# Gated cross-attention and a mixture of experts on one core: the experts' up weights split into high and low parts ahead of the expert stage

### Which function is being tuned?

```python
x = x + tanh(g_xattn) * xattn(layernorm(x), ctx)       # 16 heads of 64, w_q, w_kv, w_out, tanh(gate)
x = x + tanh(g_ffn) * ffn(layernorm(x))

def ffn(xt):                                           # 8 experts, the best 2 of each token, H = 512
    logits = xt @ gate_w.T + gate_b
    top_v, top_i = top_k(logits, 2)
    h0 = einsum('td,ehd->eth', xt, w0) + b0
    h1 = einsum('td,ehd->eth', xt, w1) + b1
    act = h0 * silu(h1)
    out_all = einsum('eth,edh->etd', act, w2) + b2
    return sum over the chosen two of softmax(top_v) * out_all
```

### Which lines change?

In turns 1 and 2 of the attention, once in each pair of heads, one of 16 chunks (one up matrix of one expert, 128x1024) is brought from DRAM, rounded by ScalarE, subtracted by GpSimd, and both parts are stored to a DRAM buffer. The expert stage loads both parts of all experts and keeps them resident; the split within each tile is gone. The resident biases give way to double buffers that are loaded for each tile, by ScalarE's queue for tiles 2 to 5 and by SyncE's for the others. The output rows `yw` have two buffers rather than four, the first gathers wait for the end of the attention, and TensorE takes the up weights at an address that depends on the tile's expert.

```diff
+CHUNKS = 2 * E
+EARLY_E, NO_OT_E = 4, 6
+BIAS_BY_ACT = 6
+def chunk_at(i, k):
+    return (i - 1) * PAIRS + k if i in (1, 2) else None
...
+        w_parts = nc.dram_tensor("w_parts_dram", [E, P, 4 * WU], F32, kind="Internal").ap()
...
+            part_raw = sb("part_raw", [P, 2, WU], F32, attn)
+            part_hi = sb("part_hi", [P, 2, WU], F32R, attn)
...
+            wu = sb("wu", [P, E, 4 * WU], F32R, moe)
+            w2 = sb("w2", [P, E, H // P, D], F32, moe)
+            b_up = sb("b_up", [P, 2, 2 * H], F32, moe)
+            b_down = sb("b_down", [P, 2, D], F32, moe)
-            we = sb("we", [P, E, WE + BE], F32, moe)
-            wu_hi = sb("wu_hi", [P, 2, 2 * WU], F32R, moe)
-            wu_lo = sb("wu_lo", [P, 2, 2 * WU], F32R, moe)
-            yw = sb("yw", [P, UNROLL, D], F32, moe)
+            yw = sb("yw", [P, 2, D], F32, moe)
...
+        def load_b_up(eng, t, e):
+            wait(eng, h0_read, t - 1)
+            eng.dma_start(b_up[:, t % 2, :], b_exp[e, 0:2 * H].broadcast_to([P, 2 * H])).then_inc(ld_b_up[t % 2], 16)
+        def load_b_down(eng, t, e):
+            wait(eng, y_read, t - 1)
+            eng.dma_start(b_down[:, t % 2, :], b_exp[e, 2 * H:].broadcast_to([P, D])).then_inc(ld_b_down[t % 2], 16)
...
+            def load_raw(n):
+                wait(sp, parts_st, 32 * (n - 1))
+                sp.dma_start(part_raw[:, n % 2, :], w_exp[n // 2][:, n % 2 * WU:(n % 2 + 1) * WU]).then_inc(ld_raw[n % 2], 16)
+            def store_parts(n):
+                at = n % 2 * 2 * WU
+                sp.wait_ge(part_hi_ok, n + 1)
+                sp.dma_start(w_parts[n // 2][:, at:at + WU], part_hi[:, n % 2, :].bitcast(F32)).then_inc(parts_st, 16)
+                sp.wait_ge(part_lo_ok, n + 1)
+                sp.dma_start(w_parts[n // 2][:, at + WU:at + 2 * WU], part_raw[:, n % 2, :]).then_inc(parts_st, 16)
...
+            sp.wait_ge(parts_st, 32 * CHUNKS)
             sp.wait_ge(pj_ready, pj_at(B - 1, PAIRS - 2, ("V", 1)) + 1)
-            for e in range(E):
-                if e == EARLY_E:
-                    sp.wait_ge(o_evac, B * PAIRS)
-                if e == NO_OT_E:
-                    sp.wait_ge(pj_ready, PJ_TAIL + QC)
-                    store_x1(B, B - 1)
-                load_expert(e)
-                if e == 2:
-                    load_res(B, B - 1)
-                expert_loaded(e)
+            load_up(0)
+            load_res(B, B - 1)
+            for e in range(1, EARLY_E):
+                load_up(e)
+            sp.wait_ge(exp_done, B * TURN_SLOTS)
+            load_up(EARLY_E)
+            sp.wait_ge(o_evac, B * PAIRS)
+            load_down(0)
+            sp.wait_ge(tok_ok, 3)
+            for t in range(2):
+                load_bias(sp, t)
+            load_down(1)
+            load_up(EARLY_E + 1)
+            for e in range(EARLY_E):
+                expert_loaded(e)
...
+            for t in range(BIAS_BY_ACT, NT):
+                load_bias(sp, t)
...
+            def part_low(n):                                   # GpSimd, after the pair's last normalise
+                pool.wait_ge(part_hi_ok, n + 1)
+                nc.gpsimd.tensor_tensor(part_raw[:, n % 2, :].bitcast(F32R), part_raw[:, n % 2, :], part_hi[:, n % 2, :].bitcast(F32),
+                                        ALU.subtract).then_inc(part_lo_ok, 1)
...
-                low_w(t + 2, t + 2)                            # GpSimd, every tile
-            pool.wait_ge(pj_ready, pj_at(B - 1, PAIRS - 2, ("V", 1)) + 1)
+            pool.wait_ge(o_evac, B * PAIRS)
...
+            def part_high(n):                                  # ScalarE, once a pair
+                act.wait_ge(ld_raw[n % 2], 16 * (n // 2) + 16)
+                nc.scalar.copy(part_hi[:, n % 2, :], part_raw[:, n % 2, :]).then_inc(part_hi_ok, 1)
...
             def high_xT(t, j):
+                act.wait_ge(experts_ok, expert(act, t) + 1)
...
-                    high_w(t + AHEAD, j + AHEAD)               # ScalarE, every tile
...
-                if e_next is not None:
-                    low_w(t + 1, j + 1, e_next)                # VectorE, every tile
...
-                wait(dve, added, t * 16 - 16 * (UNROLL - 1))
+                landed(ld_b_down, t, j, m)
+                wait(dve, added, t * 16 - 16)
...
-                pe.wait_ge(w_lo_pool if m else w_lo_dve, t + 1)
-                       lambda c: wu_hi[:, j, m * WU + c * H:m * WU + (c + 1) * H],
-                       lambda c: wu_lo[:, j, m * WU + c * H:m * WU + (c + 1) * H]).then_inc(ready, 1)
+                       lambda c: flat(wu[:, e, at + c * H:at + (c + 1) * H]),
+                       lambda c: flat(wu[:, e, at + WU + c * H:at + WU + (c + 1) * H])).then_inc(ready, 1)
```

More of the change, by code:

```diff
@@ L63 @@
 BE = 2 * H + D
-EARLY_E, NO_OT_E = 4, 5
+CHUNKS = 2 * E
+EARLY_E, NO_OT_E = 4, 6
+BIAS_BY_ACT = 6
 STEP = 3 * QC
@@ L299, in build @@
             k_lo = sb("k_lo", [P, 2, S], F32R, attn)
+            v_sb = sb("v_sb", [P, 4, QC, P], F32, attn)
+            oT = sb("oT", [P, PAIRS, S], F32, attn)
+            wo = sb("wo", [P, PAIRS, D], F32, attn)
+            prob = sb("prob", [P, 2 * SLOTS, 2, S], F32, attn)
+            probT = sb("probT", [P, 2, 2, S], F32, attn)
             nmax = sb("nmax", [P, 8, 2], F32, attn)
@@ L363, in build @@
             sem(n) for n in ("meta_step", "tile_ok", "rows_ld", "rowsT_ok", "tok_ok"))
+        ld_raw = [sem(f"ld_raw{r}") for r in range(2)]
+        part_hi_ok, part_lo_ok, parts_st = sem("part_hi_ok"), sem("part_lo_ok"), sem("parts_st")
         ld_e = [sem(f"ld_expert{e}") for e in range(E)]
+        ld_w2 = [sem(f"ld_w2_{m}") for m in range(2)]
+        ld_b_up, ld_b_down = ([sem(f"{n}{r}") for r in range(2)] for n in ("ld_b_up", "ld_b_down"))
         experts_ok = sem("experts_ok")
         idx_ok, idx_add_ok = sem("idx_ok"), sem("idx_add_ok")
-        wu_hi_ok, w_lo_dve, w_lo_pool, xT_hi_ok = (sem(n) for n in ("wu_hi_ok", "w_lo_dve", "w_lo_pool", "xT_hi_ok"))
+        xT_hi_ok = sem("xT_hi_ok")
         xg_ld = [sem(f"xg_ld{j}") for j in range(UNROLL)]
@@ L402, in expert, with load_bias @@
             return eng.value_load(at, min_val=0, max_val=E - 1)
+        def load_b_up(eng, t, e):
[4 more added lines that the diff above has]
+            eng.dma_start(b_down[:, t % 2, :], b_exp[e, 2 * H:].broadcast_to([P, D])).then_inc(ld_b_down[t % 2], 16)
+        def load_bias(eng, t):
+            e = bass.ds(expert(eng, t), 1)
+            load_b_up(eng, t, e)
+            load_b_down(eng, t, e)
         @block.sync
@@ L449, in turn @@
                             load_res(i, i - 1)
+                    n = chunk_at(i, k)
+                    if n is not None:
+                        if n:
+                            store_parts(n - 1)
+                        else:
+                            load_raw(0)
+                        if n + 1 < CHUNKS:
+                            load_raw(n + 1)
                     if k == 3 and not first:
@@ L453, in turn @@
                         store_z3(i, i - 1)
+                    if last_turn and k == 0:
+                        store_parts(CHUNKS - 1)
             turn(0, first=True)
@@ L458, in _, with load_up, load_down @@
             turn(B - 1, last_turn=True)
-            def load_expert(e):
-                sp.dma_start(we[:, e, 0:WE], w_exp[e]).then_inc(ld_e[e], 16)
-                sp.dma_start(we[:, e, WE:], b_exp[e:e + 1, :].broadcast_to([P, BE])).then_inc(ld_e[e], 16)
+            def load_up(e):
+                sp.dma_start(wu[:, e, :].bitcast(F32), w_parts[e]).then_inc(ld_e[e], 16)
+            def load_down(m):
+                at = slice(m * E // 2, (m + 1) * E // 2)
+                sp.dma_start(w2[:, at].rearrange("p e c d -> p e (c d)"),
+                             w_exp[at, :, 2 * WU:WE].rearrange("e p n -> p e n")).then_inc(ld_w2[m], 16)
             def expert_loaded(e):
-                sp.wait_ge(ld_e[e], 32)
+                sp.wait_ge(ld_e[e], 16)
+                sp.wait_ge(ld_w2[e * 2 // E], 16)
                 sp.sem_inc(experts_ok, 1)
+            sp.wait_ge(parts_st, 32 * CHUNKS)
             sp.wait_ge(pj_ready, pj_at(B - 1, PAIRS - 2, ("V", 1)) + 1)
-            for e in range(E):
-                if e == EARLY_E:
-                    sp.wait_ge(o_evac, B * PAIRS)
-                if e == NO_OT_E:
-                    sp.wait_ge(pj_ready, PJ_TAIL + QC)
-                    store_x1(B, B - 1)
-                load_expert(e)
-                if e == 2:
-                    load_res(B, B - 1)
+            load_up(0)
[13 more added lines that the diff above has]
+                expert_loaded(e)
+            sp.wait_ge(pj_ready, PJ_TAIL + QC)
+            for e in range(NO_OT_E, E):
+                load_up(e)
+            store_x1(B, B - 1)
+            for e in range(EARLY_E, E):
                 expert_loaded(e)
             store_z3(B, B - 1)
+            for t in range(BIAS_BY_ACT, NT):
+                load_bias(sp, t)
             sp.wait_ge(added, 16 * NT)
```

(86 more changed lines are left out.)

8 lines of the change are left out of this document (removed).

### What did one profiled run look like?

How to read it: one execution, slowest core, us unless ns; L and a number is a source line. 1 busy time by engine, 2 the same in 40 slices (tenths; PEclk the granted TensorE clock), 3 DMA queues, 4 the chain that set the end, 5 groups by cost and what they waited for, 6 DMA issues and landing times.

```text
span 914.5 us, 13803 instructions
## 1 busy us (share of the span) xinstructions
PE 798.7 (87%) x4494; PEld 568.0 (62%) x4495; DVE 602.5 (66%) x1017; ACT 486.0 (53%) x995; POOL 539.6 (59%) x443
## 2 busy tenths in 40 slices
PE   3799999999999999999999997888767888777783
PEld 2566666666666676756677664467545666566662
DVE  5666565656776747677555677358887676767762
ACT  4566676446566535567635555425545555555551
POOL 5754455334457424448515445546788898888883
PEclk9999999999999999999999999899998999999998
DMA  7100001000003001000000002858223222222222
GB/s 234 66 1 1 1 21 51 1 24 24 1 1 70 1 10 37 25 1 1 1 1 24 24 1 98 254 203 310 62 35 34 43 35 41 36 39 34 34 34 24
DMA packets 24107, 44.34 MB, mean 48 GB/s; under 512 B 4176, under 2 KB 18896, under 8 KB 23024
## 3 DMA queue, kind: packets, MB, share of 16 engines
q1 hardware_dynamic: 15408, 33.05, 10.6%
q0 software_dynamic: 8640, 10.53, 7.4%
HBM read 33.83 MB, written 9.73 MB: 48 GB/s over the span
## 4 chain that ended last, share of the span: by engine, by line
PE 65%; DVE 11%; issue 8%; ACT 6%; DMA 4%; POOL 4%; DVEq 0%; POOLq 0%; SPq 0%; ACTq 0%
PE proj L1284 13%; PE trans L1359 11%; PE attn_out L1348 9%; PE scores L1284 8%; PE scores L1369 8%; PE proj L1321 5%; PE attn_out L1522 5%; ACT prob L702 3%; DVE nmax L1093 2%; DMA out_x<-yw,idx_add 2%; DMA oT<-in_w_q 1%; DMA xg<-z_dram,idx 1%; PE scores L1514 1%; DVE probT L1105 1%; DVE k_lo L871 1%
## 5 line engine op out<-in xcount | busy, mean ns | idle before, releaser
L535 POOL TENSOR_TENSOR prob<-prob,rsum 128x1024 f32<-128x1024 f32 x128 | 241.9, 1894 | 277.6 <-DVE rsum L1099 276.3
L702 ACT ACTIVATE prob<-scores,nmax 128x512 f32<-128x512 f32 x256 | 174.4, 691 | 164.2 <-DVE nmax L1093 164.2
L1093 DVE TENSOR_REDUCE nmax<-scores 128x2 f32<-128x1024 f32 x128 | 150.5, 1217 | 7.3 <-PE scores L1369 6.5
L1359 PEld LDWEIGHTS trans<-ident,prob 128*128 128x128 f32 x1024 | 114.1, 142 | 59.8 <-issue 39.8
L1359 PE MATMUL trans<-ident,prob 128*128 128x128 f32 x1024 | 138.7, 278 | 9.0 <-ACT probT L710 8.0
L1105 DVE COPY probT<-trans 128x512 f32<-128x512 f32 x128 | 87.9, 686 | 56.6 <-PE trans L1359 56.2
L1348 PE MATMUL attn_out<-probT,v_sb 128*64 128x512 f32 x512 | 124.2, 605 | 0.1
L1284 PE MATMUL scores<-wu_hi,xT_hi 128*128 128x512 f32 x156 | 70.9, 455 | 51.9 <-issue 47.4
L710 ACT COPY probT<-trans 128x512 f32<-128x512 f32 x128 | 76.5, 598 | 44.4 <-PE trans L1359 44.4
L871 DVE TENSOR_TENSOR wu_lo<-we,wu_hi 128x1408 fp32r<-128x1408 f32 (+2 forms) x39 | 87.5, 2243 | 0.9 <-ACT wu_hi L803 0.6
L611 POOL DMA_INDIRECT out_x<-yw,idx_add x39 | 66.6, 1707 | 34.5 <-issue 9.2
(11 more groups left out here) (192 smaller groups left out, 1497.2 us busy)
## 6 DMA issues: line engine op xcount, KB each, us to landing
we<-in_w_exp SPq DMA_DIRECT2D x8, 1536.0 KB, 6.8
we<-in_b_exp SPq DMA_DIRECT2D x8, 640.0 KB, 8.4
z<-in_x SPq DMA_DIRECT2D x4, 512.0 KB, 5.9
ctx_raw<-in_ctxT SPq DMA_DIRECT2D x4, 512.0 KB, 5.4
x_res<-in_x SPq DMA_DIRECT2D x4, 512.0 KB, 7.5
out_x<-x_res SPq DMA_DIRECT2D x4, 512.0 KB, 3.0
z_dram<-z SPq DMA_DIRECT2D x4, 512.0 KB, 2.9
oT<-in_w_kv SPq DMA_DIRECT2D x1, 1024.0 KB, 9.4
```

Of the source, the lines that this page charges most:

```text
L535: nc.gpsimd.tensor_tensor(pv, pv, rsum[:, r, :].unsqueeze(2).broadcast_to([P, 2, S]), ALU.mult).then_inc(p_ready, 1)
L702: e = nc.scalar.activation(prob[:, g % 8, h, :], sc[:, s % 2, h, :], ACT.Exp, bias=nmax[:, g % 8, h:h + 1], scale=1.0, accum_out=ssum[:, g ...
L1093: nc.vector.tensor_reduce(nmax[:, g % 8, :], sc[:, s % 2, :, :], axis=AX.X, op=ALU.max, negate=True).then_inc(max_done, 1)
L1359: last = nc.tensor.transpose(tps[h][:, qc * P:(qc + 1) * P], prob[:, v % 2 * SLOTS + qc, h, kc * P:(kc + 1) * P], ident[:, :])
```

### How long did it take before?

| | |
|---|---|
| median of 3 timed runs | 920.92 us |
| profiled execution, its own time | 916.33 us |
| its span in the profile | 914.5 us |
| TensorE matmul busy | 798.7 us (87%) |
| VectorE busy | 602.5 us (66%) |
| GpSimd busy | 539.6 us (59%) |
| ScalarE busy | 486.0 us (53%) |
| `wu_hi` copies on ScalarE, 39 | 74.2 us, 1905 ns each |
| `wu_lo` on VectorE (39) / on GpSimd (39) | 87.5 us / 66.6 us |
| DMA over the span | 44.34 MB, mean 48 GB/s |
| chain of waits: TensorE / VectorE / issue | 65% / 11% / 8% of the span |

### What did the forecast say?

GpSimd was taken to set the expert stage's pace at 7.26 us a tile, then TensorE at 5.40 us. Gains of 45 and 4 us less costs of 5, 3 and 1 us: about 40 us less, 881 us (864 to 906).

### Faster or slower?

Change in run time: -5.0%.

The change made the kernel faster: 873.88 us as the median of 4 runs (872.96 to 875.67), against 920.39 us (916.86 to 924.68). The ratio is 0.9496, with a 95% interval from 0.9472 to 0.952, so about 46.5 us less.

The account below looks back on a forecast made before the run.

Parts of the forecast that it names:

- TensorE's idle 1.86 us in each late tile, ahead of `up0`: Expert stage: booked to issue, but read as a wait for GpSimd's `wu_lo`, ending 0.11 us after it; 1.86 of 7.26 us.
- GpSimd's index copy: Expert stage: noted as taking 1.58 us while VectorE subtracts for 2.49 us; no saving of its own was put down.
- TensorE's own work of 5.40 us a tile: Expert stage: with GpSimd below 5.7 us a tile, TensorE's own work of 5.40 us would set the pace.
- About 45 us from the waits: Expert stage: of 47.4 us of issue idle ahead of the up products, some 45 us would go.
- 4 us from the first tiles: Start of the expert stage: the first tiles, which wait for VectorE too, would give about 4 us.
- 3 us for a later start: Expert stage start: 2 MB instead of 1 MB of up weights per expert, four experts' down weights first; costs 3 us.
- 1 us for addresses and late biases: Expert stage: addresses by register and biases that land late would cost 1 us.
- The strongest way to the other side: Expert tiles: biases landing after 8.4 us keep tiles at 7.3 us or more, time 932 us; slower by over 1%: 0.07.
- 5 us for the attention: Attention: ScalarE and GpSimd have room for 16 chunks, but in fixed order; at an estimated 0.3 us each, 5 us.

### Why was the prediction right, and where its terms were off?

The prediction said 881 us (864 to 906) and faster by about 40 us; it became 873.88 us, 46.5 us faster. Two terms were mis-sized in opposite directions: the expert stage gave 10 us more than was put down, and the attention cost 8 us more. That the time came within 7 us is in part luck.

**The main cause.** The time came from the expert stage, where GpSimd had set the pace with a round of 7.26 us a tile while TensorE needed only 5.2 us. With the split of the weights left out of the tiles of the kernel before, and nothing else changed, the time fell from 921.74 to 864.5 us, and the expert stage from 354.0 to 302.6 us; in the full change it is 298.7 us.

**TensorE's idle 1.86 us in each late tile, ahead of `up0` (the product with w0), was read as a wait for GpSimd's subtraction, though the profile booked it to issue: right.** With only GpSimd's subtraction left out of the kernel before the idle time went and the kernel took 878.26 us. Lining up ends and starts of two engines found what the releaser column didn't name.

**GpSimd's index copy was seen to take 1.58 us while VectorE subtracts, but the sum gave it no term of its own: it was worth as much as the subtraction itself.** With only VectorE's subtraction left out of the kernel before, GpSimd's stayed, the copy fell from 1.58 to 0.19 us, a late tile from 7.08 to 5.74 us, and the kernel took 879.54 us. The Trainium skill ("SBUF — State Buffer", section "SBUF: two separate sides") describes a port pair that the two engines lock for a whole instruction, where a VectorE operation with two SBUF inputs and a GpSimd operation that reads SBUF exclude each other. By that page both the long copy here and the long routing operations in the attention are expected, and the traces agree: the copy takes 1.58 us beside the subtraction and 0.19 us without it.

**TensorE's own work of 5.40 us a tile would set the new pace: right, and nearly right in size.** A late tile took 5.18 us over 23 tiles. The 5.40 us were a tile minus one idle time, read while the waits were still there: over these tiles TensorE's busy time itself fell from 125.48 to 117.43 us for the same products, at a granted clock of 1.00 instead of 0.97.

**About 45 us from the waits and 4 us from the first tiles, less 3 us for a later start and 1 us for addresses and late biases, made 45 us net for the expert stage: it gave 55.3 us, and the terms lay elsewhere.** All but 0.2 us of the 47.4 us of issue waits went, but only 34.7 us of them lay in the last 23 tiles; these gave 43.7 us because TensorE's busy time fell by 8 us as well, a term that the sum did not have. From the first result to the 16th the gain was 4.6 us, near the 4 us put down, and this is luck. TensorE's waits of 9.9 us for issue and 5.0 us behind VectorE went there, while new ones came: 8.2 us for gathered rows (1.8 us before) and 4.9 us for the low part of the rows (2.1 us before), with the granted clock at 0.91 instead of 0.97. With the split alone left out of the kernel before, this stretch gained 10.6 us.

**The later start of 3 us was the step that failed: from the issue of the first load of expert weights to the first result it took 60.08 us instead of 66.74, 6.7 us less.** The loads add nothing there: the experts of the tiles are known 40.0 us behind the first load before and 39.7 us after. From there to the first up product it took 13.75 us before (600.45 to 614.20 us) and 9.37 us after (613.49 to 622.86 us). What filled the time before:

```profile
601.58 3.70 ACT L803 CAST wu_hi<-we 128x2048 fp32r x2 [6.56 <-DVE tile_e L1087]
...
605.14 4.66 POOL L623 TENSOR_TENSOR wu_lo<-we,wu_hi 128x1024 fp32r<-128x1024 f32 x2
...
605.33 5.55 DVE L871 TENSOR_TENSOR wu_lo<-we,wu_hi 128x1024 fp32r<-128x1024 f32 x1 [0.61 <-ACT wu_hi L803]
...
612.54 1.22 DVE L871 TENSOR_TENSOR wu_lo<-we,wu_hi 128x1024 fp32r<-128x1024 f32 x1 [0.34 <-issue]
...
614.20 0.47 PE L1284 MATMUL scores<-wu_hi,xT_hi 128*128 128x512 f32 x1 [2.84 <-issue]
```

ScalarE's two copies come first. Then VectorE's subtraction of 1024 columns takes 5.55 us while GpSimd's two run, and 1.22 us when nothing of GpSimd's is beside it. I had counted what the loads add and not what the split takes away. No run left the split out of the first two tiles alone, so the share of the 6.7 us is read from these rows and not measured by itself.

**The strongest way to the other side was late biases (a tile's bias is issued only once an older tile is read): the late tiles were spared, the first ones were not.** A bias lands in 3.9 us as the median and a late tile lasts 5.2 us, so from 720 us on VectorE waits 1.2 us for one and TensorE not at all. Beside the weight loads one took 10.4 us to land, for the third tile:

```profile
642.92 0.69 DVE L1265 TENSOR_TENSOR h<-scores,b_up 128x512 f32<-128x512 f32 x1 [8.64 <-DMA b_up<-in_b_exp]
...
645.32 0.79 PE L1327 MATMUL scores<-wu,xT_hi 128*128 x1 [4.24 <-DVE xT_lo L929]
```

VectorE waits 13.0 us for biases in all, and TensorE 4.24 us behind this one. With the split left out and the biases resident, TensorE waited only 0.2 us for the low part of the rows in this stretch, against 4.9 us in the full change. So the 1 us put down for addresses and late biases was too small, by about 4 us.

**5 us for the attention: wrong in size and in its reason.** It cost 13.3 us. I had looked at room on the engines (ScalarE 218 and GpSimd 192.54 of 400 us) and spread an estimate of 0.3 us over all chunks. The cost is not spread: it lies where a GpSimd subtraction of 2.4 us falls beside a small two-input operation of VectorE's routing, and that is so for four of the 16. Each of these four operations took 2.1 to 2.3 us instead of 0.2 us, and TensorE's next wait for `k_lo` (the low part of the keys' projection, which VectorE makes) was 1.9 to 2.1 us longer. With only GpSimd's 16 subtractions left out of the attention the kernel after took 861.81 us and the attention was 14.4 us shorter; with only ScalarE's 16 copies left out it took 872.17 us; with both left out and the transfers kept, 863.15 us. About 8 us of the cost are TensorE's longer waits (13.0 us for `k_lo` against 4.9 us) and 4.7 us are longer busy time for the same matmuls (422.73 against 418.05 us, and 416.84 us without the subtractions). That goes with the granted clock, which was 0.91 instead of 1.00 as a mean over the two stretches of 40 us around the four; that the clock is its cause is read from the rows, not run by itself.

**What stays open.** In the kernel before with the split left out, late tiles take 5.3, 6.0, 4.55 and 6.0 us in turn and 5.38 us as a mean, 0.2 us more than in the full change, whose addresses depend on the expert and which has fewer buffers. TensorE is idle for 5.5 of 124 us there and for 1.6 of 119 us in the full change. No run took that apart.

### What carries over to other kernels?

Where two engines take turns round a tile, look at instructions that are far longer than their shape warrants (a copy of one column in 1.58 us): another engine holds them up, and removing that other engine's work shortens the pace of an engine you didn't touch. Price background work not by idle shares but by what starts beside it: on GpSimd, 16 subtractions of 2.4 us cost 13 us of an attention that had half of GpSimd free, all of it from the four that started beside a small VectorE operation, while ScalarE copies and 24 MB of transfers at the same places cost about nothing. Before trusting a sum of shares, leave each part out alone: here either of two subtractions was worth 42 to 44 us and both with the copy 57 us. And where a term comes out as forecast, look whether its parts did: the 4.6 us of the first tiles were 15 us of waits gone and 9 us of new ones, with a lower clock.

### What did the runs show of the hardware that was not expected?

A SCALAR_TENSOR_TENSOR of 128x32 took 2.30 us when it started 0.12 us behind a GpSimd TENSOR_TENSOR of 128x1024, and 0.19 us without it. The effect goes both ways: a VectorE subtraction of 1408 columns took 1,617 ns with GpSimd's subtraction gone and 2,371 ns with it, and one of 1024 columns took 5.55 us beside two of GpSimd's and 1.22 us alone. VectorE's additions with one input in PSUM stayed at 680 to 693 ns in all 78 instances of the kernel after.

TensorE's clock made short idle times dearer: in the attention of the kernel after, 8.3 us more idle time came with 4.7 us more busy time for the same matmuls. Four stretches of that kernel, around 246 to 258 us and 685 to 695 us (busy time by engine, clock):

```profile
246.00:252.00 6.00, 3.48 (x18) 2.66 (x17) 3.54 (x6) 4.24 (x11) 2.27 (x2) 0.86 0.45 147
252.00:258.00 6.00, 6.00 (x35) 3.73 (x34) 4.27 (x8) 3.67 (x8) 1.83 (x2) 0.85 0.22 87
```

```profile
685.00:690.00 5.00, 0.00 (x0) 0.00 (x0) 0.00 (x0) 0.63 (x1) 4.12 (x5) 0.72 0.41 147
690.00:695.00 5.00, 3.78 (x9) 2.81 (x10) 1.71 (x3) 0.37 (x1) 0.46 (x2) 0.50 0.33 67
```

Around the stop of 2.52 us the clock is 0.86 and 0.85 as a mean, also while TensorE is already busy again; after it had stood for 6.55 us, waiting for a gather, the next 5 us are at 0.50, the lower level of 1.2 GHz. The Trainium skill ("TensorE: Matmul & The Clock Gate", section "What's actually happening") says that the clock is granted by recent activity and has just these two levels; the trace agrees, with means between 0.50 and 1.00 where a stretch holds both.
